# Rotary projection: the second matrix product replaced by transfers that exchange halves

## What was changed

The rotary projection gets a function of its own. TensorE makes one product a step. VectorE multiplies it by the sines into `turned` and by the cosines into `plain`; four transfers from SBUF to SBUF, of 32 partitions each, write `turned` with its halves exchanged into `swapped`; VectorE adds `plain` and `swapped` one step later. Three buffers rotate instead of two. The first residue (`full` minus `hi`) goes from VectorE to GpSimd. The bias is added to the residual on GpSimd in the attention that follows. SyncE issues the exchanges of step n ahead of the stores of step n-3. The steps are written out instead of looped, and the two exchanged weight matrices leave the inputs.

```diff
-                    if rope:
-                        at = (3 + which) * D + gg * P
-                        for ch in range(DC):
-                            mm = pe.matmul(ps_rot[:, k % 2, :], w[:, ch, at:at + P],
-                                           c.xt[:, ch, b, 1:S + 1], start=ch == 0, stop=ch == DC - 1)
...
-                        dve.scalar_tensor_tensor(out=plain[:, k % 2, :], in0=ps[:, k % 2, :],
-                                                 scalar=qkb[:, gg, which:which + 1], in1=cos[:, which, :],
-                                                 op0=ALU.add, op1=ALU.mult).then_inc(turn_ok, 1)
-                        dve.scalar_tensor_tensor(out=turned[:, k % 2, :], in0=ps_rot[:, k % 2, :],
-                                                 scalar=qkb[:, gg, 2 + which:3 + which], in1=sin[:, which, :],
-                                                 op0=ALU.add, op1=ALU.mult).then_inc(turn_ok, 1)
-                        done += turns
+                    if cls and which == 1:
                         dve.wait_ge(turn_ok, b * per_image + done)
-                        dve.tensor_tensor(full[:, k % 2, 1:], plain[:, k % 2, :], turned[:, k % 2, :],
-                                          ALU.add).then_inc(full_ok, 1)
...
-                    if bias is not None:
-                        h = c.h[:, bass.ds(b * NQ + k, 1), :].rearrange("p a n -> p (a n)")
-                        pool.tensor_tensor(h, h, bias[:, :], ALU.add)
...
+def project_rotary(c, tag, w, qkb, vb, heads, rope):
+    nc = c.nc
+    DEEP = 3
+    HALF = HD // 2 * HG
+    steps = B * 4
...
+            def swap(n):
+                sp.wait_ge(turned_ok, n + 1)
+                for at in range(0, P, HALF):
+                    back = at // HALF % 2 * -2 * HALF + HALF + at
+                    sp.dma_start(swapped[at:at + HALF, n % DEEP, :], turned[back:back + HALF, n % DEEP, :]
+                                 ).then_inc(swapped_in[n % DEEP], 16)
...
+            def store(n):
+                b, k = n // 4, n % 4
+                which, gg = k // 2, k % 2
+                dst = (c.qd, c.kd[S + 1])[which]
+                sp.wait_ge(hi_ok, n + 1)
+                sp.wait_ge(mid_ok, n + 1)
+                sp.wait_ge(lo_ok, n + 1)
+                for i in range(2):
+                    sp.dma_start(dst[b, 2 * gg + i].rearrange("i d h t -> (d h) i t"),
+                                 parts[i * HD * HG:(i + 1) * HD * HG, :, k, span(k)]).then_inc(stored[k], 16)
+                if (b, k) in ((1, 1), (1, 3)):
+                    g = k // 2
+                    sp.wait_ge(stored[0], 16 + STEP_STORES)
+                    load_queries(sp, c, 0, g, heads.qs[g], heads.loaded[g])
+                elif (b, k) in ((1, 2), (2, 0)):
+                    g = b - 1
+                    sp.wait_ge(stored[2], 16 + STEP_STORES)
+                    load_keys(sp, c, 0, g, heads.ks[g], heads.loaded[g])
+            for i in range(4):
+                sp.sem_inc(stored[i], 16)
+            for n in range(steps):
+                swap(n)
+                if n >= DEEP:
+                    store(n - DEEP)
+            for n in range(steps - DEEP, steps):
+                store(n)
...
+            for n in range(steps):
+                b, k = n // 4, n % 4
+                which, gg = k // 2, k % 2
+                if n >= 2:
+                    pe.wait_ge(plain_ok, n - 1)
+                for ch in range(DC):
+                    mm = pe.matmul(ps[:, n % 2, :], w[:, ch, which * D + gg * P:which * D + gg * P + P],
+                                   c.xt[:, ch, b, 1:S + 1], start=ch == 0, stop=ch == DC - 1)
+                mm.then_inc(qk_mm, 1)
+                if n >= 2:
+                    pe.wait_ge(v_ok, n - 1)
+                for ch in range(DC):
+                    mm = pe.matmul(ps_v[:, n % 2, 0:D], c.xt[:, ch, b, 1 + k * P:1 + k * P + P],
+                                   w[:, ch, 2 * D:3 * D], start=ch == 0, stop=ch == DC - 1)
...
+            def rotate(n):
+                which, gg = n % 4 // 2, n % 2
+                dve.wait_ge(qk_mm, n + 1)
+                if n >= DEEP:
+                    dve.wait_ge(full_ok, n - DEEP + 1)
+                dve.scalar_tensor_tensor(out=turned[:, n % DEEP, :], in0=ps[:, n % 2, :],
+                                         scalar=qkb[:, gg, which:which + 1], in1=sin[:, which, :],
+                                         op0=ALU.add, op1=ALU.mult).then_inc(turned_ok, 1)
+                dve.scalar_tensor_tensor(out=plain[:, n % DEEP, :], in0=ps[:, n % 2, :],
+                                         scalar=qkb[:, gg, which:which + 1], in1=cos[:, which, :],
+                                         op0=ALU.add, op1=ALU.mult).then_inc(plain_ok, 1)
...
+            def add(n):
+                b, k = n // 4, n % 4
+                which, gg = k // 2, k % 2
+                if n >= DEEP:
+                    dve.wait_ge(rest_ok, n - DEEP + 1)
+                if which == 1:
+                    dve.tensor_copy(full[:, n % DEEP, 0:1], kcls[:, gg, b:b + 1]).then_inc(kcls_in, 1)
+                    dve.wait_ge(kcls_in, b * 2 + gg + 1)
+                dve.wait_ge(plain_ok, n + 1)
+                dve.wait_ge(swapped_in[n % DEEP], swap_dmas * (n // DEEP + 1))
+                dve.tensor_tensor(full[:, n % DEEP, 1:], plain[:, n % DEEP, :], swapped[:, n % DEEP, :], ALU.add
+                                  ).then_inc(full_ok, 1)
...
+            for n in range(steps):
+                rotate(n)
+                values(n)
+                if n:
+                    add(n - 1)
+            add(steps - 1)
...
+            def leave(n):
+                k = n % 4
+                pool.wait_ge(full_ok, n + 1)
+                pool.wait_ge(hi_ok, n + 1)
+                if n >= 2:
+                    pool.wait_ge(lo_ok, n - 1)
+                pool.tensor_tensor(rest[:, n % 2, span(k)], full[:, n % DEEP, span(k)], hi[:, k, span(k)],
+                                   ALU.subtract).then_inc(rest_ok, 1)
+            def third_part(n):
+                k = n % 4
+                pool.wait_ge(mid_ok, n + 1)
+                pool.tensor_tensor(lo[:, k, span(k)], rest[:, n % 2, span(k)], mid[:, k, span(k)], ALU.subtract
+                                   ).then_inc(lo_ok, 1)
...
+            for n in range(steps):
+                leave(n)
+                if n:
+                    third_part(n - 1)
+            third_part(steps - 1)
...
                 pool.tensor_copy(vs[g][:, :, :], va[:, b, g, :, :, :].rearrange("p n h s -> p n (h s)")
                                  ).then_inc(v_loaded[g], 1)
+                if bias is not None:
+                    pool.tensor_tensor(c.h[:, s, :], c.h[:, s, :], bias[:, :], ALU.add)
+            if bias is not None:
+                pool.tensor_tensor(c.h[0:B, NT, :], c.h[0:B, NT, :], bias[0:B, :], ALU.add)
...
-                    project(c, "rot", *w_rot, cls=True, heads=heads, rope=tables, bias=wo_rot[1])
-                    attend(c, "rot", causal=True, heads=heads)
+                    project_rotary(c, "rot", *w_rot, heads=heads, rope=tables)
+                    attend(c, "rot", causal=True, heads=heads, bias=wo_rot[1])
...
-    turned_q, turned_k = _by_place(_swap_halves(wq)), _by_place(_swap_halves(wk))
-    a["rot_w"] = _split_rows(np.concatenate([_by_place(wq), _by_place(wk), wv, turned_q, turned_k], axis=1))
-    a["rot_qkb"] = _columns(_by_place(bq), _by_place(bk), _by_place(_swap_halves(bq)), _by_place(_swap_halves(bk)))
+    a["rot_w"] = _split_rows(np.concatenate([_by_place(wq), _by_place(wk), wv], axis=1))
+    a["rot_qkb"] = _columns(_by_place(bq), _by_place(bk))
...
-    a["sin"] = np.tile(np.repeat(np.concatenate([-sin, sin]), HG, axis=0), (P // HD // HG, 1))
+    a["sin"] = np.tile(np.repeat(np.concatenate([sin, -sin]), HG, axis=0), (P // HD // HG, 1))
```

More of the change, by code:

```diff
@@ L239, in load_step, with project @@
     load_keys(sp, c, b, g, k, loaded)
-def project(c, tag, w, qkb, vb, cls, heads, rope=None, first=False, bias=None):
+def project(c, tag, w, qkb, vb, cls, heads, first=False):
     nc = c.nc
-    turns = 2 if rope else 0
     with c.stage() as st:
@@ L258, in project @@
         va = heads.va
-        if rope:
-            cos, sin = rope
-            turned = c.sbuf(st, f"{tag}_turned", [P, 2, S], F32)
-            plain = c.sbuf(st, f"{tag}_plain", [P, 2, S], F32)
         ps = c.psum(st, f"{tag}_ps", [P, 2, S])
-        ps_rot = c.psum(st, f"{tag}_ps_rot", [P, 2, S])
         ps_v = c.psum(st, f"{tag}_ps_v", [P, 2, S])
@@ L268, in project @@
         cls_done = c.sem(st, f"{tag}_cls_done")
-        tables = c.sem(st, f"{tag}_tables")
         qk_mm = c.sem(st, f"{tag}_qk_mm")
@@ L362, in _ @@
                 dve.wait_ge(cls_done, DC + 1)
[L363 to L368, removed]
+            per_image = 2 if cls else 0
             def split(b, k):
@@ L394, in image @@
                         done += 1
-                    if rope:
```

(149 more changed lines are left out.)

## The program it belongs to

```python
q = (x @ wq_w + wq_b).reshape(b, l, NH, HD)
k = (x @ wk_w + wk_b).reshape(b, l, NH, HD)
v = (x @ wv_w + wv_b).reshape(b, l, NH, HD)
first, second = jnp.split(inputs, 2, axis=-1)         # of q, and of k
out = jnp.concatenate([first * cos - second * sin, second * cos + first * sin], axis=-1)
...
scores = jnp.einsum('bnqh,bnkh->bnqk', q, k) / scale  # causal softmax, times v
return ctx @ wo_w + wo_b                              # wo_b: the bias that is also moved
```

## Where the time went without the edit

| what | value |
|---|---|
| time, median of 3 runs | 1917.13 us (1916.64 to 1921.95) |
| the profiled execution's span | 1926.3 us |
| rotary projection, 350 to 416 us: TensorE busy | 64.36 of 66.00 us, granted clock 1.00 |
| the same stretch: VectorE, ScalarE, GpSimd busy | 46.55, 17.79, 25.36 us |
| VectorE, one instruction: cosine, sine, sum, residue, values | 746, 742, 693, 685, 417 ns |
| ScalarE, one part (`hi`, `mid`) | 632, 628 ns |
| GpSimd, one `lo`; one bias tile | 1126, 727 ns |
| store of key parts: issue to landing, median | 3.2 us |

### One profiled run, no edit

The page is one execution under the profiler, slowest core; times in us unless marked ns, Lnnn a source line. Parts: engine busy times, 40 slices in busy tenths (PEclk is TensorE's granted clock), DMA queues, the critical chain, the costliest instruction groups (busy, mean ns, idle before and its releaser), DMA issues. The chain is left out here.

```text
span 1926.3 us, 35419 instructions
## 1 busy us (share of the span) xinstructions
PE 1472.9 (76%) x10532; PEld 874.0 (45%) x10565; DVE 1437.5 (75%) x4702; ACT 850.3 (44%) x2092; POOL 614.8 (32%) x1114
## 2 busy tenths in 40 slices
PE   7788888978788767999964677678666666666666
PEld 4222234444444454666643345454445444544455
DVE  4688885667777684111236999999999999999994
ACT  2366665224555522222234445454445554454441
POOL 3300000350000003333301445554555545455550
PEclk9799999988999987999977676756777777767767
DMA  5351230251222160111045002200130001300000
GB/s 161 100 171 52 58 93 1 58 132 42 62 53 49 56 271 15 44 41 43 31 144 140 13 21 55 57 7 9 28 83 27 10 23 44 92 2 12 1 1 13
DMA packets 72137, 111.45 MB, mean 58 GB/s; under 512 B 8685, under 2 KB 57767, under 8 KB 71213
## 3 DMA queue, kind: packets, MB, share of 16 engines
q1 hardware_dynamic: 68236, 101.18, 18.3%
q0 software_dynamic: 3744, 8.42, 1.4%
HBM read 73.86 MB, written 37.52 MB: 58 GB/s over the span
## 5 line engine op out<-in xcount | busy, mean ns | idle before, releaser
L1725 DVE MATCH_REPLACE8 top_left<-top_next,top_left 128x65 f32<-128x65 f32 (+15 forms) x768 | 321.9, 427 | 0.0
L1720 DVE MAX8 top_next<-top_left 128x8 f32<-128x65 f32 (+15 forms) x768 | 300.5, 431 | 0.0
L1159 POOL TENSOR_TENSOR top_e<-top_e,top_left 128x33 f32<-128x33 f32 (+3 forms) x254 | 188.5, 764 | 206.9 <-DVE top_left L1725 206.6
L1446 ACT ACTIVATE top_e<-top_ps_s,top_neg_max 128x129 f32<-128x129 f32 (+15 forms) x256 | 125.4, 490 | 197.4 <-POOL top_neg_max L1624 186.3
L743 DVE TENSOR_REDUCE tok_rowmax<-tok_ps_s 128x1 f32<-128x512 f32 x256 | 166.9, 688 | 29.0 <-PE tok_ps_s L585 26.2
L1289 PE MATMUL top_ps_pt<-ident,top_e 128*128 128x128 f32 x640 | 141.6, 351 | 28.3 <-issue 16.7
L743 DVE TENSOR_REDUCE rot_rowmax<-rot_ps_s 128x1 f32<-128x128 f32 (+3 forms) x256 | 115.7, 487 | 46.9 <-PE rot_ps_s L588 43.6
L2596 DVE TENSOR_TENSOR moe_hid<-moe_act_gate,moe_ps_h 128x512 f32<-128x512 f32 x39 | 26.8, 688 | 163.7 <-ACT moe_act_gate L2557 163.7
L716 ACT ACTIVATE tok_et<-tok_ps_st 128x1024 f32<-128x1024 f32 x128 | 124.1, 1021 | 51.1 <-PE tok_ps_st L619 51.1
L2496 PE MATMUL moe_ps_h<-moe_w,moe_rows_t 128*128 x312 | 142.3, 600 | 0.2 <-issue 0.2
L1458 ACT ACTIVATE top_prob_t<-top_ps_pt 128x128 f32<-128x128 f32 (+3 forms) x256 | 104.6, 430 | 75.6 <-PE top_ps_pt L1289 75.0
(11 more groups left out here) (393 smaller groups left out, 3232.8 us busy)
## 6 DMA issues: line engine op xcount, KB each, us to landing
moe_w<-in_moe_w SPq DMA_DIRECT2D x3, 4096.0 KB, 22.1
last_xs<-zeros SPq DMA_DIRECT2D x1, 5120.0 KB, 20.5
moe_got<-moe_ys SPq DMA_DIRECT2D x8, 512.0 KB, 6.4
top_vs<-v_by_position SPq DMA_DIRECT2D x16, 256.0 KB
k_parts<-rot_parts SPq DMA_DIRECT2D x16, 192.4 KB, 3.2
rot_ks<-k_parts SPq DMA_DIRECT2D x16, 192.4 KB
top_ks<-k_parts SPq DMA_DIRECT2D x16, 192.4 KB
q_parts<-tok_parts SPq DMA_DIRECT2D x16, 192.0 KB, 2.9
```

Of the source, the lines that this page charges most:

```text
L1159: eng.tensor_tensor(e[:, U % KEPT, 0:w], e[:, U % KEPT, 0:w], left[:, U % 4, 0:w], ALU.subtract).then_inc(prob_ok, 1)
L1446: act.activation(e[:, U % KEPT, 0:keys(U)], row(U), ACT.Exp, bias=neg_max[:, U % 4:U % 4 + 1]).then_inc(e_ok, 1)
L1720: dve.max(next8[:, U % 2, step // 2, :], left[:, U % 4, 0:keys(U)]).then_inc(pick, 1)
L1725: ins = dve.match_replace(left[:, U % 4, 0:w], next8[:, U % 2, step // 2 - 1, :], left[:, U % 4, 0:w], 0.0)
```

## On the chip

The edit cost 1.1% of the run time.

The kernel became slower: 1940.9 us (median of 4, 1938.25 to 1942.98) beside 1917.95 us, a ratio of 1.0111 with a 95% interval of 1.0095 to 1.0128.

A forecast was written before the change was run, and what follows sets the result against it. SyncE's queue was to bound the rotary projection in TensorE's place: 6 us gained in the steps plus 1.7 us at the start minus 4 us at the end, about 4 us, gives 1913 us, range 1903 to 1924 us.

The forecast's parts named there:

- The bias on GpSimd is off the path in both places: Rotary projection and attention: moving the bias add on GpSimd was taken to cost no time in either place.
- TensorE would be freed, and SyncE's issuing would set the pace: Rotary projection: TensorE falls to 2.6 us a step; SyncE's queue, about 3.45 us a step, sets the pace.
- one of the dangers named: Rotary projection: TensorE, idle a quarter of each step, is granted a lower clock; steps then stay near 4 us.
- The loads were priced by their issuing alone: Rotary projection: four loads of the next stage's queries and keys, about 1.6 us each, hold SyncE's queue 6.5 us.
- the 6 us of the steps: Rotary projection: gain from fifteen steps at 3.45 us, 52 us in place of 64, less 6.5 us for loads.
- the middle of 0.41 to 0.62 us: SyncE's queue: price of one issue; four exchanges take 1.6 to 2.5 us, a queue step about 3.45 us.
- The first step: Start of the rotary projection: the first step was to start 1.7 us earlier.
- the end: Last sine product to the next stage: 7.4 us was to become 11.5 us, 4 us more.
- The strongest way to the other side: Projection: issues of 0.62 us or more with exchanges behind stores, or lower TensorE clock; longer end unpaid, 1924 us; slower: 0.23.

## Review

### Why the prediction was wrong

About 4 us gained were forecast (1913 us, range 1903 to 1924 us); the kernel lost 23 us. The main cause is where the bias add was put, which the prediction priced at nothing: with the add placed later in the steps of the same attention, and all else of the change kept, that stage took 238.6 us instead of 253.6 us, and the kernel 1929.0 us instead of 1940.9 us (the kernel before took 1922.1 and 1918.0 us beside them).

**"The bias on GpSimd is off the path in both places": this step failed, and it is the larger part.** No instruction waits for the add. But in the attention it followed GpSimd's copy of the values directly, and so ran while VectorE makes two small sums of two SBUF operands each. The second took 437 ns instead of 175 ns, the row maxima behind it came later, and TensorE's scores with them: the shortest step grew from 13.84 to 14.30 us, some 5.5 us over the twelve steps that have such an add. Moved alone into the attention, in the kernel before, the adds cost 0.70% of the time (0.40 to 1.00%); with them put back into the projection, or placed later in the same stage, the changed kernel's ratio fell from 1.0111 (1.0077 when run again) to 1.0044 and 1.0035. (The interval of the second comparison, 1.0048 to 1.0105, overlaps theirs; the first, 1.0095 to 1.0128, does not.) VectorE lost 5.4 us in every trace with the add at the old spot and at most 0.2 us in the others. GpSimd was busy as long, 23.8 us, in the kernel whose add came later.

The Trainium skill says, on the page "SBUF — State Buffer" in the section "SBUF: two separate sides", that VectorE and GpSimd share one pair of SBUF ports as an exclusive lock held for a whole instruction, and that a VectorE instruction with two SBUF inputs takes part in it against a GpSimd instruction that reads SBUF. The trace agrees: the sum's 0.64 us end within 0.03 us of the add's end.

**The rest of the attention's loss, some 8 of 13.9 us beside the first trace before, goes with TensorE's clock, and why it fell so far is not settled.** In the two traces of the changed kernel the granted clock of this stage was 0.88 and 0.87, and 0.92 to 0.95 in the six others. One step of the changed kernel took 14.31 us at a clock of 1.00, another 16.60 us at 0.79, so the mix of the two levels (1.2 and 2.4 GHz) decides. Before each next scores TensorE had waited 0.97 us instead of 0.52 us. But neither half of the change shows the drop alone: with the bias moved alone the clock was 0.92 in its one trace, and with the new projection but the add elsewhere it was 0.92 to 0.94 in three. Only both together had the lower clock, and what joins them was not tried.

**TensorE would be freed, and SyncE's issuing would set the pace: right for the steps without a load.** From the stage's first product to the next stage TensorE was busy 72.6 of 80.7 us before and 50.4 of 85.7 us after. With two of the four exchanges issued by ScalarE's queue the stage fell from 92.0 to 83.1 us. On this the Trainium skill's page "DMA: Bandwidth & Descriptors" says, in the section "Issuing engines are not separate DMA queues", that several issuing engines save only the sequencer's time for issuing, usually small beside the transfer; here the four transfers of a step took 2.52 us to issue and VectorE's sum of them began some 1.6 us later, so that the issuing was the longer part, and the measurement decides. TensorE's granted clock did fall in the projection, one of the dangers named (0.91 from 350 to 411 us, where it was 1.00), but after the first two steps VectorE never waited for a product, so it cost nothing there.

**The loads were priced by their issuing alone: this step failed too, and the 6 us of the steps went here.** One transfer of an exchange took 0.63 us to issue and a step of the queue 3.96 us, where the middle of 0.41 to 0.62 us, and so 3.45 us, was taken. The trace before had prices up to 0.64 us, in a row that was not among those used:

```profile
385.26 1.91 SPq L224 DMA_DIRECT2D rot_ks<-k_parts  x3
```

Yet this was not what cost the gain: the first five of the fifteen steps took 2.5 to 3.6 us, as the stores begin three steps later, and the eleven steps without a load took 36.7 us, where 38.0 us were forecast. The four steps with a load took 27.5 us, where 3.45 us each and 6.5 us for the loads make 20.3 us. In them VectorE's sum waited for the exchange to land: it started 7.5 us after the end of the issuing behind the first load of keys and 6.0 us behind the second, where it had been 1.1 to 1.6 us in the steps ahead of the loads. All five traces of the new projection show this. That the load's data held up the exchange's is likely and not shown. So the first to the last sine product took 64.2 us, where 58.5 us were forecast and 64.6 us were needed before.

**The first step came 1.0 us earlier beside one trace and 2.3 us beside two others, where 1.7 us were forecast, and the end grew by 6.3 us, not 4 us** (7.4 to 13.7 us behind the last sine product). The first sine product stood 7.0 us behind the stage's start, 1.0 us earlier than in the first trace of the kernel before. But there the clock rose during the first products (0.66 on average); the two other traces of the old projection, with 0.50 as in all of the new, have it at 9.3 us, so that at the same clock it came 2.3 us earlier. At the end, the last exchange's data lay ready 1.7 us while the queue issued two older stores, and the four stores of the last two steps took 2.6 us to issue together. In sum the projection lost 4.9 us beside the first trace (-0.4, -1.0 and +6.3) and 3.7 us beside the second, where 4 us were to be gained.

**The strongest way to the other side** was named as dear issues, exchanges queued behind stores and a longer end, at 1924 us. The projection came out there: with the add placed later the kernel took 0.35% more than before, close to 1924 us from its 1918 us. That is in part luck, since the late landing behind the loads, which was not named, accounts for what the steps lost against the sum. The attention behind, where the larger loss fell, was not looked at.

Still open: the two kernels with the new projection and the add elsewhere were slower by 8.4 us and 6.9 us, while their projection traces show 4 to 6 us; single traces scatter too much to place the rest.

### What to carry to other kernels

An instruction that nobody waits for can still cost time: before moving work to GpSimd, look at what VectorE runs at that moment, and put it beside instructions that read PSUM, where here the same add cost nothing. Price a chain of transfers by the issuing time of its queue, with the loads and stores that share it, and set it against the engine it relieves: four exchanges and two stores took 3.96 us a step, so that taking a product of 1.7 us away shortened a step of 4.29 us by only 0.33 us. Then look at when a transfer lands that is issued behind a large load, since the wait for it can be longer than all the issuing (7.5 us here). After a change, compare the traces stage by stage before explaining anything; the larger loss was in the stage with the smaller edit.

### What the runs showed of the hardware

VectorE's instructions took far longer beside some of GpSimd's than elsewhere. At the start of the changed projection the scaling of the cosine table (428 ns before, where it came after the long fill) began beside GpSimd's shorter fill and ended 0.27 us behind the long one:

```profile
339.39 3.98 DVE L577 TENSOR_SCALAR rot_cos<-rot_cos 128x512 f32<-128x512 f32 x1 [1.33 <-PEq L94]
339.74 3.36 POOL L632 MEMSET rot_va<- 128x3840 f32 x1
```

Here VectorE reads a single SBUF tensor and GpSimd only writes; all five traces of the new projection show 3.98 us. In the same stage the sum of two f32 tiles took 895 ns on average instead of 693 ns; the long ones ran beside GpSimd's subtractions.

The issuing time did not follow the size: a transfer of 32 partitions and 64 KB took 0.63 us to issue, a store of 192 KB 0.65 us, and the parts of a load in the projection before 0.41 to 0.64 us (the mean of three).

An exchange issued right behind a load of keys landed late in all five traces: VectorE's sum started 7.0 to 8.2 us after the issuing had ended behind the first load, 6.0 to 6.9 us behind the second. Ahead of the loads it was 0.9 to 1.8 us in the four traces with one queue.
